# The last two groups' messages of a graph kernel, issued inside the stage that follows

### What does this kernel compute?

```python
row, col = (edge_index[0], edge_index[1])
K = typed_linear(x, Wk, bk, node_type)
...
att, v = edge_msgs(K[row], Q[col], V[row], e1, e2)
att_i, v_i = edge_msgs(K[col], Q[row], V[col], e2, e1)
att = seg_softmax(att, col, n)
att_i = seg_softmax(att_i, row, n)
res = (v * att[:, :, None]).reshape(-1, H * DK)
res = jnp.concatenate([res, e0], axis=1)
res_i = (v_i * att_i[:, :, None]).reshape(-1, H * DK)
res_i = jnp.concatenate([res_i, e0], axis=1)
agg = jax.ops.segment_sum(res, col, num_segments=n) + jax.ops.segment_sum(res_i, row, num_segments=n)
```

### Which lines change?

The last two groups' messages are no longer sent at the end of the edge stage. POOL sends them in `soften(0)`, after the two small memsets, then waits for all messages to land, and then goes on to the wait for `keys_set` and the memset of `acc`. The waits for the scores and values of these two groups are dropped, since they were made before the barrier between the stages; the four semaphores `msg_out` are taken out of the set that is cleared there, and the slot numbers `slot_st` and the view `msg` live on beyond the stage. As the messages are still read from the array of `xn` in the softmax part, its key, end and carry rows lie in the array of `res`, in both directions.

```diff
+        msg_out = [nc.alloc_semaphore(name=f"msg_out{n}") for n in range(4)]
+        msg = xn[:].rearrange("p b c -> p (b c)")[:, 0:4 * G * d.OUT].rearrange("p (s g c) -> p s g c", s=4, g=G)
+
+        def send_messages(pool, a):
+            s = a.slot(4)
+            pool.sem_inc(pool_turn, 1)
+            for g in range(G):
+                pool.indirect_dma_start(to_src_dram[:, :], bass.IndirectOffsetOnAxis(ap=slot_st[:, s, g:g + 1], axis=0),
+                                        msg[:, s, g, :], None).then_inc(msg_out[s], 16)
...
                 def send(a):
-                    s = a.slot(4)
                     pool.wait_ge(slot_staged, a.t + 1)
                     pool.wait_ge(reduced, a.t * 4 + 4)
                     pool.wait_ge(values_out, a.t * 2 + 2)
-                    pool.sem_inc(pool_turn, 1)
-                    for g in range(G):
-                        pool.indirect_dma_start(to_src_dram[:, :], bass.IndirectOffsetOnAxis(ap=slot_st[:, s, g:g + 1], axis=0),
-                                                msg[:, s, g, :], None).then_inc(msg_out[s], 16)
+                    send_messages(pool, a)
...
                 walk(pool, NG, step)
-                send(At(0, NG - 2))
-                send(At(0, NG - 1))
-                for s in range(4):
-                    pool.wait_ge(msg_out[s], 16 * G * len(range(s, NG, 4)))
...
                 att = (att_dst, att_src)[way]
-                flat = xn[:].rearrange("p b c -> p (b c)")
+                flat = res[:].rearrange("p b c -> p (b c)")
...
                         pool.memset(keys[:, ET + 1:, :], 8192.0 * STEP).then_inc(outer, 1)
                         if way == 0:
+                            for t in (NG - 2, NG - 1):
+                                send_messages(pool, At(0, t))
+                            for s in range(4):
+                                pool.wait_ge(msg_out[s], 16 * G * len(range(s, NG, 4)))
                             pool.wait_ge(keys_set, 1)
                             pool.memset(acc[:], 0.0).then_inc(acc_clear, 1)
                             pool.wait_ge(acc_clear, 1)
```

More of the change, by code:

```diff
@@ L211, in gnn_ffn_kernel @@
         type_i = sbuf(top, "type_i", [P, NB], I32)
+        slot_st = sbuf(top, "slot_st", [P, 4, d.G], I32)
         logits = sbuf(top, "logits", [P, NB, d.X])
@@ L920, in gnn_ffn_kernel @@
             row_st = sbuf(ctx, "row_st", [P, 4, G], I32)
-            slot_st = sbuf(ctx, "slot_st", [P, 4, G], I32)
             rec_st = sbuf(ctx, "rec_group", [P, 2, G * 8])
@@ L929, in gnn_ffn_kernel @@
             prod = sbuf(ctx, "prod", [P, 2, 2, H * DK])
-            msg = xn[:].rearrange("p b c -> p (b c)")[:, 0:4 * G * d.OUT].rearrange("p (s g c) -> p s g c", s=4, g=G)
             ps_dst = psum(ctx, "ps_dst", [P, G, 512])
@@ L943, in gnn_ffn_kernel @@
             kv_in = sems(*[f"kv_in{n}" for n in range(4)])
-            msg_out = sems(*[f"msg_out{n}" for n in range(4)])
             kept = sems(*[f"kept{n}" for n in range(4)])
```

### What does the profiler show before the change?

One profiled execution on the slowest core, in us unless ns is written; L12 is line 12 of the kernel. 1 busy time (PEld: TensorE's weight loads), 2 busy tenths in 40 slices (PEclk: granted clock), 3 DMA queues, 4 the chain that ended last, 5 costly groups with the idle time before them and its releaser, 6 DMA issues. The chain is left out here.

```text
span 3770.2 us, 61256 instructions
## 1 busy us (share of the span) xinstructions
PE 2508.4 (67%) x12402; PEld 1476.5 (39%) x12403; DVE 2127.7 (56%) x4800; ACT 1268.1 (34%) x4787; POOL 1767.7 (47%) x1834
## 2 busy tenths in 40 slices
PE   3983666662666666666666488886888265089995
PEld 2442544440222222222222343345333134089994
DVE  9663766651555555555555677777777538322223
ACT  0222433331332333332333156653666111033331
POOL 3006777774777777777777323321333632511110
PEclk6895555555777887787787589996999695599997
DMA  8239111112666676676667257742666862355555
GB/s 272 87 102 308 65 53 53 53 37 83 209 201 206 208 214 205 201 214 206 205 205 206 63 145 182 179 127 73 173 172 173 273 204 68 135 179 181 181 181 176
DMA packets 460406, 608.56 MB, mean 161 GB/s; under 512 B 106626, under 2 KB 394758, under 8 KB 459831
## 3 DMA queue, kind: packets, MB, share of 16 engines
q1 hardware_dynamic: 366498, 378.96, 32.7%
q0 software_dynamic: 76096, 211.88, 19.2%
q10 hardware_dynamic: 17748, 16.97, 1.5%
HBM read 422.37 MB, written 185.20 MB: 161 GB/s over the span
## 5 line engine op out<-in xcount | busy, mean ns | idle before, releaser
L1474 PE MATMUL ps_key<-xn,key_hot 128*128 128x260 f32 x1760 | 584.7, 433 | 88.2 <-DVE acc L1451 69.4
L1202 PE MATMUL ps_dst<-wide,node_hot 128*128 x880 | 607.1, 854 | 10.8 <-ACT xn L1143 10.7
L1014 POOL DMA_INDIRECT messages_to_src<-xn,slot_st x440 | 428.7, 974 | 220.9 <-issue 142.7
L1004 POOL DMA_INDIRECT kv<-node_rows,row_st x440 | 421.4, 958 | 145.4 <-issue 133.4
L753 POOL DMA_INDIRECT edge_records<-rec_st,place x416 | 405.3, 974 | 129.9 <-issue 125.6
L1451 DVE TENSOR_TENSOR acc<-acc,ps_key 128x260 f32 x880 | 374.1, 425 | 157.1 <-PE ps_key L1474 104.9
L1474 PEld LDWEIGHTS ps_key<-xn,key_hot 128*128 128x128 f32 x1760 | 266.4, 189 | 406.2 <-DVE acc L1451 296.8
L1202 PEld LDWEIGHTS ps_dst<-wide,node_hot 128*128 128x128 f32 x880 | 234.6, 280 | 373.6 <-issue 373.6
L1143 ACT COPY xn<-ps_dst 128x384 f32<-128x384 f32 x220 | 105.4, 479 | 761.9 <-DVE prod L1075 761.9
L1065 DVE TENSOR_TENSOR ps_dst<-ps_dst,emb 128x128 f32<-128x128 f32 x220 | 64.9, 295 | 489.1 <-PE ps_dst L1202 488.5
L1188 PE MATMUL ps_rt<-ident,rec_group 128*32 128x128 f32 x110 | 33.7, 306 | 428.6 <-ACT rec_group L1107 419.5
(11 more groups left out here) (387 smaller groups left out, 5060.4 us busy)
## 6 DMA issues: line engine op xcount, KB each, us to landing
w<-in_L_ffn_W SPq DMA_DIRECT2D x57, 1024.0 KB
messages_to_dst<-kv SPq DMA_DIRECT2D x110, 512.0 KB, 4.1
xn<-messages_to_dst SPq DMA_DIRECT2D x110, 512.0 KB, 3.8
xn<-messages_to_src SPq DMA_DIRECT2D x110, 512.0 KB, 3.6
lo_row<-lo_rows SPq DMA_DIRECT2D x52, 512.0 KB
rel_row<-rel_rows SPq DMA_DIRECT2D x110, 128.0 KB, 4.5
kvq_by_type<-qkv SPq DMA_DIRECT2D x43, 252.0 KB, 2.0
w<-in_L_ffn_W SPq DMA_DIRECT2D x1, 8192.0 KB
```

Of the source, the lines that this page charges most:

```text
L1004: pool.indirect_dma_start(kv[:, s, g, 0:ROW], None, kvq_dram[:, :], bass.IndirectOffsetOnAxis(ap=row_st[:, s, g:g + 1], axis=0)).then_inc( ...
L1014: pool.indirect_dma_start(to_src_dram[:, :], bass.IndirectOffsetOnAxis(ap=slot_st[:, s, g:g + 1], axis=0), msg[:, s, g, :], None).then_inc ...
L1202: last = pe.matmul(ps_dst[:, g, 0:ROW], node_hot[:, h, g, :], tab[:, ds(at[g], 1), :].rearrange("p o c -> p (o c)"), start=True, stop=True)
L1474: pe.matmul(ps_key[:, g, 0:d.MSG], key_hot[:, a.slot(2), g, :], ring[:, a.slot(4), g, :], start=True, stop=True).then_inc(summed, 1)
```

### What were the times without the change?

| | |
|---|---|
| median of three executions | 3777.8 us (3774.9 to 3779.64) |
| the profiled execution | 3772.03 us, span 3770.2 us |
| busy in the span | PE 67%, DVE 56%, POOL 47%, ACT 34% |
| message writes (L1014), POOL | x440, 428.7 us busy, mean 974 ns |
| mean granted TensorE clock, as a share of full speed | 0.769 |

### What happened to the run time?

About level: a run takes 0.42% less time than it did.

| | before | changed |
|---|---|---|
| first comparison, medians of six executions | 3777.82 us (3774.9 to 3779.64) | 3762.39 us (3750.39 to 3770.21) |
| second comparison, medians of 27 and 8 executions | 3769.58 us (3762.57 to 3773.63) | 3757.95 us (3755.53 to 3761.52) |
| the profiled execution | 3772.03 us, span 3770.2 us | 3770.21 us, span 3768.4 us |

The first comparison has the ratio 0.9958, with a 95% interval of 0.9943 to 0.9972: 15.4 us faster by the medians. The second has 0.9975 (0.9965 to 0.9985), 11.6 us. The forecast was 3773.0 us, 5 us faster and within 0.2%. The gain is more than twice that in both. The kernel before has another level in each comparison, so a time is set only beside those of its own comparison.

A forecast was written before the change was run, and what follows sets the result against it. The prediction took the gap between edge stage and first softmax part as bound by POOL; -8.2 us there plus 3.2 us given back made -5.0 us, from 3777.8 to 3772.8. It expected 3773.0 us, between 3768.0 and 3779.0.

The forecast's parts named there:

- The first step: Between edge stage and first softmax part: every engine waits for POOL; with sends gone VectorE ends last at 2100.5.
- The second step: At the edge stage's end: clearing and barriers cost some 6.3 us after the landing, and they stay.
- the first term of the sum: Between the stages: the softmax part starts near 2106.8, 8.2 us earlier.
- The third step: In the first softmax part: the late memset of the sums holds VectorE up, so 3.2 us are given back.
- The rival on the slower side: Softmax loop: POOL's issues and VectorE's small operations hold each other up, 12 us given back, 3782 us; slower: chance 0.04.
- The sum: Whole kernel: -8.2 us between the stages plus 3.2 us given back, -5.0 us or 0.13%, from 3777.8 to 3772.8.
- The way past 0.2%: Softmax part: the memset's hold is absorbed once more, giving 3769.6 us; faster by over 0.2%: chance 0.22.

### Why was the prediction wrong, and where it was right?

**The main cause.** Ahead of the barrier at the end of the edge stage POOL drains its queue. This is a record named DRAIN, whose work begins when POOL's own last work has ended. It took 7.25 us there, in which all other engines waited. In the kernel before, VectorE's idle time of 14.56 us between the stages was made of four pieces: 4.63 us in which POOL still issued messages behind VectorE's last operation, 1.69 us until they had landed and POOL had passed its waits, 7.25 us of the drain, and 1.0 us of barriers and clearing of semaphores. With the sends moved, POOL's last issue ends 7.8 us ahead of VectorE's last operation, and its drain, 6.61 us, runs under that work. Only 1.23 us of idle time are left, 13.33 us less. Less the 2.05 us that the softmax part became longer, that is -11.3 us by the traces. The times gave -15.4 us in one comparison and -11.6 us in another, with intervals that both hold -11.3.

**The first step, where the gap comes from: right, in part by luck.** The prediction said that everybody waits for POOL at the end of the edge stage and that VectorE would be last once the sends are gone. In the changed kernel POOL's drain ended at 2108.1 and VectorE's last operation at 2109.3. That VectorE was last by these 1.2 us was luck, as the prediction knew of no drain: with only one of the two groups moved, the drain ended 5.0 us behind VectorE's last operation and VectorE idled 5.99 us.

**The second step, the fixed cost: wrong, and the step that failed.** The prediction put the landing at 3.6 us behind the end of the last issue, took the 6.3 us from there to the next part for clearing and barriers, and said that "they stay". But POOL had passed its waits 1.69 us behind that issue, and of the 8.25 us that followed clearing and barriers took 1.0. The rest was the drain, which stands behind POOL's own last work and not behind whoever ends last, so it left the path with the sends. This mis-sized the first term of the sum, the earlier start of the softmax part: it was to be -8.2 us, 4.6 for issues and 3.6 for the landing, and it measured -13.33. Issues and landing gave only 4.63 and 1.69 of that, and the drain gave the 7.25 us that the term left out (the three make 13.57 us; the idle time that is left, 1.23 us, is 0.24 above the barriers' 1.0 of before). It could have been read off beforehand: the record of 7.25 us was in the trace of the kernel before, among those of the queue that the busy times leave out. With only the wait for the landing moved out of the stage, the idle time fell by 1.7 us, to 12.86. With a POOL memset of 5.43 us put ahead of the drain, behind the landing, it grew by 5.3 us, to 19.87, and the kernel became 0.14% slower (interval 0.04% to 0.23%). Both times the drain ended 7.26 us behind POOL's last work.

**The third step, what is given back: right in kind, too large by half.** 3.2 us were forecast for the late memset, and 2.05 were measured. The memset started 13.2 us into the part, near the 13.7 that were forecast, and held the small copy for 10.07 us. The scans of the step behind had started under the held copy and ended with it, so eleven steps had to be caught up and not twelve. That step of 0.84 us and the 0.5 us by which the memset started earlier make up the difference: the part reached the key rows at 33.54 us instead of 34.8. With the memset put ahead of the sends the part had 74.03 us again, which shows that it is the cause. The Trainium skill states on its page "SBUF — State Buffer", in the section "SBUF: two separate sides", that a VectorE operation in a 2-port performance mode and a GpSimd operation share a pair of ports as an exclusive lock, so that the one that starts first has it for its whole instruction and the other fully blocks. The trace agrees for the small copies: those that were held ended within 0.03 us of the memset. VectorE as a whole was not blocked. A scan that started 0.11 us into the memset took its usual 0.42 us, and the scans that took 9.40 and 9.06 us had started behind the held copy. That the copy runs in such a mode is shown by no run.

**The rival on the slower side: seen, and small.** The prediction named a mutual hold of POOL's issues and VectorE's small copies. In the softmax part of the changed kernel these copies took 0.39 us instead of 0.17 while POOL issued, and the issues took up to 1.14 us instead of 0.96; each such copy ended 0.02 to 0.03 us ahead of the issue beside it. The eight sends lasted 10.9 us instead of 10.1. It isn't a fixed price: with the memset put ahead of the sends, copies and issues met at other moments and took 0.17 and 0.96 to 0.97 us. Nothing of it reached the end of the part, as the steps are paced at 1.44 us by TensorE and ScalarE: at the last copy ahead of the memset VectorE stood where it would have stood without.

**The sum.** The forecast was -8.2 us between the stages and 3.2 us given back, -5.0 in all. With the measured terms it is -13.33 + 2.05 = -11.3 us, 0.30%, which is outside the 0.2% on which the chances were set. The way past 0.2% that the prediction did name, that the memset's hold would be absorbed once more, was not what happened: 2.05 us of it stayed. The new places of the buffers and semaphores have no part in it: with them alone, and the sends at their old place, the kernel took 3770.66 us beside 3769.58.

**What stays open.** The first comparison shows 4 us more than the traces account for. Its interval holds the 11.3 us, and the second comparison shows no such rest. No run tells whether the 4 us are more than chance. The edge stage differs by up to 10.6 us between executions, with the sends moved or not; no run told why.

### What carries over to other kernels?

When POOL is the last engine in a stage that ends in a barrier, look at the records of its queue there, by the line of the block's end: a drain costs time behind its last indirect transfer, even when the transfers have landed. Let POOL finish first, by putting its last transfers into the next stage, where it has nothing on the path. How early is enough is read from the drain's end beside the end of the other engines' last work: here eight transfers were enough and four were not. A wait moved by itself, without the issues, took only its own 1.7 us from the idle time. And put long POOL work that blocks VectorE at the start of a loop that has slack left to catch up in, not behind the sends.

### What did the runs show of the hardware?

In blocks with few indirect transfers the length of POOL's drain goes with the number that the block issued. Three records follow (by the line of a block's end), two of the kernel before and one of the kernel with one group moved (of the last, the larger of the two values belongs to the first softmax part):

```profile
L1753 POOLq DRAIN  x1: 4153/4153/4153, 3298.1 to 3298.1; - x1
```

```profile
L1884 POOLq DRAIN  x1: 4715/4715/4715, 3728.9 to 3728.9; - x1
```

```profile
L1243 POOLq DRAIN  x2: 184/284/383, 2131.0 to 2519.1; - x2
```

The first stands behind 50 issues, the second behind 57, and the last, 0.38 us, behind 4. The drain behind the changed kernel's 8 sends took 0.71 us, though a memset of 10.93 us lay between; with the memset ahead of the sends it took 0.71 us as well. From 4 to 57 issues this is 0.082 us for each. In long blocks it is less in all: 7.25 us behind 880 issues and, in an earlier block of the kernel before, 2.67 us behind 440:

```profile
L695 POOLq DRAIN  x1: 2675/2675/2675, 884.7 to 884.7; - x1
```

Still the last issues count: 6.93 us behind 876 and 6.61 us behind 872, 0.08 us for each left out. What the drain does, and why 880 issues don't cost 72 us, no run shows.
